# Ordering the loads of x before the context, and taking the context's maximum by columns and TensorE

## What was changed

The loads of x tiles 4 to 7 move ahead of the context loads and of most later weights; context tiles are reduced two a step in steps 4 to 7, each into a column of its own, and one reduction over 8 columns follows. At step 8 TensorE turns the column of 128 maxima into a row on every partition, and VectorE reduces it at step 9; GpSimd's all-partition maximum goes.

```diff
-        RHS_OUT = PROJECT_STEPS - 4
+        RHS_OUT = TILES + 1          # both are 9
         def context_tiles(s):
-            return {FIRST: (0,), FIRST + 1: (1, 2), FIRST + 2: (3, 4)}.get(s, (s,) if s < TILES else ())
+            return (2 * (s - CT), 2 * (s - CT) + 1) if CT <= s < TILES else ()
...
             sp.dma_start(rope_sb, rope.rearrange("(a p) t d -> p a t d", p=P)).then_inc(rope_loaded, 16)
-            for t in range(2, 4):
+            for t in range(2, 6):
                 load_x(t)
+            load_matrix(3)
+            load_x(6)
+            load_matrix(4)
+            load_x(7)
             for t in range(4):
                 load_ctx(t)
-            load_matrix(3)
+            load_matrix(5)
             sp.dma_start(rhs_turned, rhs_t.rearrange("(a p) c -> p a c", p=P)).then_inc(rhs_loaded, 16)
-            for i in range(4, 6):
-                load_matrix(i)
...
             for s in range(PROJECT_STEPS):
                 if 4 <= s < TILES:
-                    load_x(s)
                     load_ctx(s)
...
+            def turn_context_max():
+                pe.wait_ge(ctx_max_ready, 1)
+                pe.wait_ge(v_copied, 2)
+                pe.transpose(w_ps[:, 0:P], ctx_max[:, :].broadcast_to([P, P]), ident[:, :]).then_inc(ctx_turned, 1)
...
+                if s == TILES:
+                    turn_context_max()
...
             def context_max(t):
                 slot = t % 4
                 dve.wait_ge(ctx_loaded[slot], 16 * (t // 4 + 1))
-                dve.wait_ge(ctx_max_ready, t + 1)
-                dve.tensor_reduce(tile_max[:, :], ctx_sb[:, slot], AX, ALU.max, apply_absolute_value=True
+                dve.tensor_reduce(tile_max[:, t:t + 1], ctx_sb[:, slot], AX, ALU.max, apply_absolute_value=True
                                   ).then_inc(tile_max_ready, 1)
-                dve.wait_ge(tile_max_ready, t + 1)
-                dve.tensor_tensor(ctx_max[:, :], ctx_max[:, :], tile_max[:, :], ALU.max).then_inc(ctx_max_ready, 1)
+                if t == TILES - 1:
+                    dve.wait_ge(tile_max_ready, TILES)
+                    dve.tensor_reduce(ctx_max[:, :], tile_max[:, :], AX, ALU.max).then_inc(ctx_max_ready, 1)
...
             def make_gain():
-                dve.wait_ge(ctx_reduced, 1)
+                dve.wait_ge(ctx_turned, 1)
+                dve.tensor_reduce(ctx_top[:, :], w_ps[:, 0:P], AX, ALU.max).then_inc(gain_chain, 1)
...
-                if s == TILES:
-                    pool.wait_ge(ctx_max_ready, TILES + 1)
-                    pool.partition_all_reduce(ctx_top[:, :], ctx_max[:, :], P, bass.bass_isa.ReduceOp.max
-                                              ).then_inc(ctx_reduced, 1)
```

## The computation

```python
# per batch element: x and ctx are [1024, 512], C = 512, 16 maps of 32, 8 heads of 64
x = x + attn(_layernorm(x), Wq, Wk, Wv, Wproj, lq1, lk1, lq2, lk2)
x = x + xattn(_layernorm(x), ctx, ctx, W1, b1, W2, b2, gamma, beta)
x = x + ffn(_layernorm(x), rhs)

# attn (differential attention)
q = apply_rotary(rmsnorm(x @ Wq.T), cos, sin); k = apply_rotary(rmsnorm(x @ Wk.T), cos, sin); v = x @ Wv.T
attn = softmax(causal(q @ k.T / sqrt(32)));  attn = attn[:, :, 0] - lam * attn[:, :, 1]
out = layernorm(attn @ v) * (1 - LAMBDA_INIT);  return out @ Wproj.T

# xattn
attn = softmax(Q @ ctx.T / sqrt(512));  X = layer_norm(Q + attn @ ctx)
return layer_norm(relu(X @ W1.T + b1) @ W2.T + b2 + X)

# ffn: int8 rounding by row of lhs and by column of rhs, product, and both scales back
```

## Baseline

| | |
|---|---|
| time, median of 3 runs | 562.28 us (560.75 to 564.2) |
| profiled execution, its own time | 560.7 us |
| its span, slowest core (core 7) | 558.9 us |
| spans of the 8 cores | 540.3 to 558.9 us |
| PE, DVE, POOL, ACT busy | 81%, 66%, 42%, 36% of the span |
| attention's first score on core 7 | 138.43 us |
| granted clock of TensorE, 52 to 80 us | 0.81 |
| granted clock of TensorE, 92 to 119 us | 0.73 |
| granted clock of TensorE, 215 to 340 us and 340 to 559 us | 0.91 and 0.93 |
| VectorE idle before the statistics of x, until x landed, all tiles | 20.7 us |

### One profiled run, no edit

The page is one execution under the profiler, slowest core; times in us unless marked ns, Lnnn a source line. Parts: engine busy times, 40 slices in busy tenths (PEclk is TensorE's granted clock), DMA queues, the critical chain, the costliest instruction groups (busy, mean ns, idle before and its releaser), DMA issues.

```text
span 558.9 us, 6900 instructions; the slowest of 8 cores (540.3 to 558.9 us)
## 1 busy us (share of the span) xinstructions
PE 452.5 (81%) x2240; PEld 204.4 (37%) x2240; DVE 368.9 (66%) x645; ACT 203.7 (36%) x394; POOL 236.7 (42%) x284
## 2 busy tenths in 40 slices
PE   2880785882989999899988999999966697999634
PEld 1340342442343443233344444444322354555311
DVE  3743997965756667464674587877786555465894
ACT  3441342352556665443623325325421122221100
POOL 2112453307646666665444561736363232022133
PEclk9996798786687888788999999999999699999976
DMA  8977004064348431211201001020001200000001
GB/s 226 311 179 172 1 2 113 0 166 98 114 123 190 121 82 51 77 38 39 75 2 52 25 1 56 21 57 20 1 1 38 74 2 1 0 1 0 2 19 56
DMA packets 34179, 36.43 MB, mean 65 GB/s; under 512 B 5472, under 2 KB 23904, under 8 KB 34144
## 3 DMA queue, kind: packets, MB, share of 16 engines
q1 hardware_dynamic: 34144, 36.00, 24.0%
HBM read 29.69 MB, written 6.29 MB: 64 GB/s over the span
## 4 chain that ended last, share of the span: by engine, by line
PE 44%; DVE 21%; issue 12%; POOL 10%; DMA 5%; ACT 4%; SPq 4%; POOLq 0%; DVEq 0%; ACTq 0%
PE bank L685 9%; PE bank L697 8%; PE bank L625 8%; PE bank L713 7%; DMA shared<-in_x 4%; POOL attend_sb L967 4%; PE bank L611 3%; PE bank L676 3%; DVE small L1171 2%; POOL head_fac L1399 2%; POOL o_all L1387 1%; DVE shared L1056 1%; DVE shared L1038 1%; PE bank L637 1%; SPq L424 1%
## 5 line engine op out<-in xcount | busy, mean ns | idle before, releaser
L842 ACT ACTIVATE attend_sb<-bank 128x512 f32<-128x512 f32 (+1 forms) x192 | 84.2, 491 | 107.1 <-PE bank L613 68.1
L967 POOL TENSOR_TENSOR attend_sb<-attend_sb 128x512 f32<-128x512 f32 (+3 forms) x80 | 83.5, 1043 | 54.9 <-ACT attend_sb L842 37.7
L625 PE MATMUL bank<-attend_sb,v_all 128*64 128x512 f32 (+3 forms) x384 | 93.1, 567 | 1.9 <-ACT attend_sb L848 0.7
L967 DVE TENSOR_TENSOR attend_sb<-attend_sb 128x512 f32<-128x512 f32 (+3 forms) x80 | 57.3, 717 | 20.4 <-ACT attend_sb L842 13.2
L611 PE MATMUL bank<-attend_sb 128*128 128x512 f16 (+1 forms) x192 | 58.7, 360 | 8.2 <-issue 3.9
L548 PE MATMUL bank<-shared 128*128 128x512 f16 x192 | 48.7, 416 | 3.5 <-DVE shared L1025 3.5
L1416 POOL TENSOR_TENSOR small<-small,eps 128x1 f32<-128x1 f32 x32 | 7.5, 234 | 92.6 <-DVE small L1173 92.6
L611 PEld LDWEIGHTS bank<-attend_sb 128*128 128x128 f16 x192 | 18.9, 102 | 45.9 <-issue 21.6
L697 PE MATMUL bank<-shared 128*128 128x512 f16 x144 | 33.2, 389 | 0.2 <-DVE shared L1165 0.2
L713 PE MATMUL bank<-shared 128*128 128x512 f16 x144 | 32.1, 379 | 0.0
L625 PEld LDWEIGHTS bank<-attend_sb,v_all 128*64 128x64 f32 x384 | 20.8, 145 | 29.8 <-issue 27.6
(11 more groups left out here) (183 smaller groups left out, 874.9 us busy)
## 6 DMA issues: line engine op xcount, KB each, us to landing
attend_sb<-qk_scratch SPq DMA_DIRECT2D x160, 64.0 KB, 2.0
shared<-in_ctx SPq DMA_DIRECT2D x16, 256.0 KB, 7.0
qk_scratch<-shared SPq DMA_DIRECT2D x16, 256.0 KB, 3.4
shared<-in_x SPq DMA_DIRECT2D x14, 256.0 KB, 4.2
attend_sb<-in_L_xattn_W_t SPq DMA_DIRECT2D x4, 512.0 KB, 14.9
shared<-in_ctx_t SPq DMA_DIRECT2D x8, 256.0 KB, 5.6
out<-shared SPq DMA_DIRECT2D x6, 256.0 KB, 2.0
attend_sb<-in_L_attn_Wq_t SPq DMA_DIRECT2D x2, 512.0 KB, 6.6
```

Source lines behind the costliest of these rows:

```text
L625: last = pe.matmul(o_ps[m * VD:(m + 1) * VD, q0:CHUNK], v_all[:, j, h * VD:(h + 1) * VD], probs_of(p, j, m), start=(j == 0), stop=(j == ke ...
L842: act.activation(probs_of(p, j, m), s_ps(n)[:, span(p, j):CHUNK], ACT.Exp, scale=MAP_SCALE).then_inc(expd, 1)
L967: eng.tensor_tensor(acc, acc, probs_of(p, j, m), ALU.add).then_inc(added[m], 1)
```

## Measured

Change in run time: -5.2%.

| | before | after |
|---|---|---|
| time, median | 563.18 us (560.75 to 564.2, 4 runs) | 533.74 us (532.13 to 544.64, 4 runs) |
| time after / time before | | 0.948 (95% interval 0.943 to 0.954) |
| profiled execution, its own time | 560.7 us | 532.13 us |
| its span, core 7 | 558.9 us | 530.3 us |
| spans of the 8 cores | 540.3 to 558.9 us | 522.5 to 530.3 us |

The kernel became 5.2% faster. Nearly all of it is won ahead of attention. The times given for the experiments leave out executions in which two cores or more have a lower granted clock and take some per cent longer (as in the 544.64 us here), but the profiles of two experiments, the old order of loads and the rows behind the context tiles, are of such executions, and there the four cores of the undisturbed die alone give the same first score within 0.2 us.

The account below looks back on a forecast made before the run. VectorE's in-order stream was taken to bound the stage before attention's first score; its terms summed to 28 to 31 us, nearly all let through, less 1 us, giving 533 us, range 524 to 545.

Parts of the forecast that it names:

- late context tiles: First stage: 1 us taken off the gain for context tiles that arrive late and for a fuller TensorE.
- x tile 4: First stage: VectorE idles 13.89 us for this tile; loaded before weights and rows it should be in time, 12 to 14 us.
- x tile 7: First stage: VectorE's 3.90 us wait behind the second scratch store; only context tile 7 stands there now, about 2.5 us gained.
- The running maximum: First stage: VectorE's 1.87 us operation waits for GpSimd's addition; a 0.69 us reduction replaces it in three steps, about 5 us.
- GpSimd's all-partition maximum: First stage: it delays tile 5's cosine, and VectorE waits for tile 6's sine; without it 8 to 9 us gained.
- Nearly all of it through to the end: Attention and tile phases keep their order and are bound by other work, so nearly all of 28 to 31 us passes through.
- A lower clock in attention: Earlier attention draws clock 0.84, not 0.92, after 215 us; some 30 us return, 564 us with late context tiles; slower: 0.01.

Follow-up runs that it names:

- the rows behind the context tiles: Changed kernel with lambda's four vectors and the four broadcast rows loaded behind context tile 6, not ahead of context tile 4; 533.1 and 535.4 us.

## Review

### Why the prediction was right, and where a term of it was not

The forecast was 533 us, from 27 to 30 us off attention's first score that were to reach the end nearly whole; measured were 533.7 us. (Its terms add up to 27.5 to 30.5 us, which it rounded up to 28 to 31, and 1 us came off for late context tiles.) The main cause of the measured outcome is that VectorE, whose fixed order of work sets the pace up to attention's first score, lost three kinds of waits: for x tiles, for GpSimd's addition during the running maximum, and for GpSimd behind its all-partition maximum. Its last multiplication by the inverse norm ends 0.1 us before the first score in both kernels, at 138.33 and 112.92 us on the slowest core. The first score moved from 138.43 to 113.03 us on the slowest core, and the time from 562.28 us in the first runs (563.18 us with one more) to 533.74 us. Three runs put one part back each and were read at the first score, as the mean of the two middle cores (110.5 us in the changed kernel and 111.6 us in its repetition):

| put back | first score | later by | kernel's time |
|---|---|---|---|
| the old order of loads | 124.6 us | 13.0 to 14.1 us | 548.8 us |
| GpSimd's all-partition maximum | 120.4 us | 8.7 to 9.8 us | 542.2 us |
| the running maximum of two columns | 116.7 us | 5.1 to 6.1 us | 540.8 us |
| sum, and the whole change | 138.8 us before | 26.8 to 30.1 us; 27.2 to 28.3 us | 535.0 us with nothing put back |

- **x tile 4, forecast 12 to 14 us.** The load of this tile stood behind all weights and broadcast rows, was issued at 36.15 us and landed at 51.3 us. With it ahead of them VectorE measures the tile at 37.89 us instead of 51.31 us, 13.4 us earlier. This is the largest part, and it was sized right.
- **x tile 7, forecast 2.5 us of a wait of 3.90 us.** This term was mis-sized. The wait went entirely, and the context tile that still stands behind the scratch store cost nothing. But the 1 us taken off for late context tiles was too small: on core 7 VectorE waits 5.03 us for the context tiles of step 6, and 0.2 to 5.8 us on the eight cores, with a median of 2.8 us. The two terms together, less the late context tiles, were forecast at 13.5 to 15.5 us, and putting the old order back cost 13.0 to 14.1 us. The late context tiles are the larger error of the two, and they account for core 7's first score coming 25.4 us earlier and not the 27 to 30 us that the sum gave; on the middle cores it came 28.3 us earlier. With the broadcast rows and lambda's vectors loaded after context tile 6, the waits were 0.3 to 1.8 us and the middle first score came at 108.8 us, against 111.6 us: the tiles queue behind those loads. The kernel's time did not show this gain (533.1 and 535.4 us, against 532.5 to 539.6 us).
- **The running maximum, forecast 5 us.** Reading an operation on one column that took 1.87 us as a wait for GpSimd was right. Its end fell on the end of GpSimd's addition (96.66 and 96.65 us), and with the running maximum put back it was 1.88 us while GpSimd added and 0.16 us just after. It is worth 5.1 to 6.1 us. The Trainium skill, "SBUF — State Buffer", section "Who interferes with whom", says that a VectorE instruction with both inputs in SBUF contends with a GpSimd instruction that reads SBUF, and that `tensor_reduce` does not on trn2. The trace agrees: in step 5 of the changed kernel both reductions take 1.27 us together from 49.19 us, beside GpSimd's addition from 49.41 to 51.76 us, and in step 6, with nothing on GpSimd, 1.34 us.
- **GpSimd's all-partition maximum, forecast 8 to 9 us.** The cosine of tile 5 started 16 us after its input, and now 0.1 us after. With the maximum put back VectorE waited 9.11 us for GpSimd's addition on the slowest core and never for the maximum. With the maximum taken twice in a row the gaps around it were as long as with one, so the price is that of going over to it and back. Of what VectorE lost, 7.2 us was idle time and 2.2 us the sine of tile 6 itself, which took 3.44 us beside GpSimd's cosine and takes 1.28 us now. The part is worth 8.7 to 9.8 us.
- **What was left unsaid: the loads of q and k.** In the changed kernel the first score starts 0.1 us after VectorE's last norm on five cores, and 0.8 to 1.3 us after it on three, where it ends a wait for these loads. Both limits stand at nearly the same place. Later gains on VectorE alone would meet that one.
- **Nearly all of it through to the end.** This step did not hold as meant. The kernel took 28.5 us less, with core 7's first score 25.4 us earlier, and the close agreement with the forecast of 29 us is in part luck, as it hides two effects. On the median core the time after the first score grew from 413.3 to 416.8 us; on core 1 the granted clock in the first 60 us of attention was 0.78 instead of 0.93. A lower clock in attention was the way to a slower end that the prediction named, for 30 us and after 215 us; it came in the first 160 us after the first score, and the whole loss was 3.5 us. That the clock is its cause is not shown by a run of its own, but in the kernel before the two cores at 0.81 and 0.77 took 419.5 and 420.5 us after the first score, and the six at 0.91 to 1.00 took 409.5 to 414.9 us. Core 7 had been the slowest by its low clock (0.884), and there the rest became 3.2 us shorter. The median core's span fell by 23.9 us alone. In a repetition, beside the kernel before on the same chip, the changed kernel took 535.0 us against 552.6 and 559.8 us, a ratio of 0.963 (0.948 to 0.978): some 21 us, and not 28.5 us.

What stays open: why all eight cores, and not two, stand at 0.76 to 0.81 at the start of attention after the change. The runs show the level and which cores have it, and not what decides it; no run tried to change it.

### What to carry to other kernels

Read the first stage of a kernel by the engine whose stream has no gaps but a few, and price each gap by what released it; here three kinds of them added up nearly exactly. An operation that is slow for its size can hold such a gap inside its own duration. When all loads go through one in-order queue, sort them by first use: wide broadcasts and late weights belong behind the first inputs, and behind every small tile that some step waits for. Before giving GpSimd one odd operation in the middle of ordinary ones, look at the idle time on both sides of it and not at its own duration.

### What the runs showed of the hardware

- An all-partition maximum of 0.38 to 0.90 us on GpSimd stood between 5.5 to 6.5 us and 7.4 to 12.4 us of nothing, over three kernels and all cores. A second one directly behind it started 0.47 to 1.00 us later and lengthened neither gap. The cost is in changing over, not in the operation.
- VectorE's maximum of two one-element columns took 0.16 us alone and up to 1.90 us when GpSimd had an addition of 128x1024 under way; on core 7 of the kernel before it ended with that addition to within 0.02 us. Its recorded duration holds the wait, so it shows as busy time and not as idle time.
- The same wait sits in larger operations. The split of a weight half reads two tiles of SBUF. Beside no work of GpSimd's it took 1.22 us (second line), 2.40 us when it began 1.03 us after GpSimd's cosine (first line), and 3.29 us when it began 0.15 us after (third line, the changed kernel). Of the 96 splits of the later weights in the two kernels 88 overlapped an operation of GpSimd's, and each ended 1.07 to 1.09 us after that operation, however early it had begun. So part of a wait that is taken out can come back in the next such operation, as in step 7 of the changed kernel. On core 7 of it these six splits take 16.4 us; alone they would take 7.3 us, an estimate from the 1.22 us.

```profile
99.30 2.40 DVE L974 SCALAR_TENSOR_TENSOR w_down<-attend_sb,w_down 128x1024 f16<-128x1024 f32 x1
...
111.85 1.22 DVE L974 SCALAR_TENSOR_TENSOR w_down<-attend_sb,w_down 128x1024 f16<-128x1024 f32 x1
```

```profile
81.01 3.29 DVE L984 SCALAR_TENSOR_TENSOR w_down<-attend_sb,w_down 128x1024 f16<-128x1024 f32 x1
```

- The granted clock has a steady level of 0.81, between 1.2 and 2.4 GHz: 80 us long on core 0 of the changed kernel, from 122 to 202 us, every stretch of 10 us shows exactly it. In the kernel before, cores 0 to 5 had 0.91 to 1.00 over 60 us from about their first score, and cores 6 and 7 had 0.81 and 0.77; in the changed kernel all eight had 0.76 to 0.81.

The windows of 10 us: in the kernel before for core 0, core 4 and core 7, then in the changed kernel for core 0 (the granted clock is the third number from the end).

```profile
180.00:190.00 10.00, 9.34 (x60) 4.09 (x60) 8.21 (x20) 8.27 (x19) 8.26 (x9) 1.00 0.39 93
...
180.00:190.00 10.00, 9.67 (x70) 4.88 (x68) 8.75 (x21) 7.17 (x20) 7.72 (x9) 1.00 0.24 84
...
180.00:190.00 10.00, 9.81 (x56) 3.96 (x53) 6.81 (x16) 6.15 (x15) 7.64 (x8) 0.81 0.52 154
```

```profile
152.00:162.00 10.00, 9.81 (x56) 4.40 (x56) 7.47 (x20) 5.89 (x16) 6.82 (x7) 0.81 0.53 151
162.00:172.00 10.00, 9.62 (x56) 4.13 (x56) 6.82 (x18) 7.27 (x17) 7.55 (x9) 0.81 0.26 85
```

The Trainium skill, "TensorE: Matmul & The Clock Gate", Part 1, tells of a peak-current limit that takes a whole die to 13/16 of the clock (81.2%) once three cores of the die run dense matmuls. The level agrees. That it holds for a whole die does not: cores 4 and 7 are on one die, and in the kernel before core 4 had 1.00 in every 10 us from 170 to 210 us, and core 7 had 0.81 in every 10 us from 180 to 220 us, each counted from its own start.
